# Convolution taps loaded as one row and repeated over the partitions by TensorE

## The edit

- The taps are loaded once, as a row of 6 KB into partition 0 of a tile that VectorE has set to zero. TensorE multiplies the tile by a matrix of ones, in three products of 512 columns, so that each of three PSUM banks holds the row on all partitions: two products behind the first 10 warm-up products (12 before), the third behind the turning of x, where the four warm-up products stood.
- VectorE makes the weights of k, v and q, in this order, from the PSUM banks; GpSimd makes none.
- c is a load of its own, on ScalarE's queue; ScalarE and VectorE read it there.
- The load of second moves from ScalarE's queue to SyncE's, behind first; the taps go on ScalarE's queue behind x and c, once the tile is cleared.
- TensorE waits for q's weights ahead of the products of k with itself (bank 6 holds q's taps until then).

```diff
-WARM = (12, 4, 12)
+WARM = (10, 0, 12)
+TAP_BANKS = (6, 5, 4)
-FIRST, N_FIRST = columns([("ident", P), ("wmod", 2 * D), ("c", 1)])
+FIRST, N_FIRST = columns([("ident", P), ("wmod", 2 * D)])
...
@@ sync
                 sp.dma_start(first[:], a["first"]).then_inc(s("first_loaded"), 16)
-                n = TAPS * D
-                for k in (1, 2, 0):
-                    sp.dma_start(taps[:, n * k:n * k + n], bass.AP(a["taps"].tensor, n * k, [[0, P], [1, n]])).then_inc(s(f"taps{k}_loaded"), 16)
+                sp.dma_start(second[:], a["second"]).then_inc(s("second_loaded"), 16)
                 sp.dma_start(third[:], a["third"]).then_inc(s("third_loaded"), 16)
...
@@ tensor
                 busy(WARM[0])
+                def repeat_taps(k):
+                    n = TAPS * D
+                    pe.wait_ge(s("taps_loaded"), 16)
+                    pe.matmul(bank[TAP_BANKS[k]], constants[:, 0:P], taps[:, n * k:n * k + n], start=True, stop=True).then_inc(s("taps_repeated"), 1)
+                repeat_taps(1)
+                repeat_taps(2)
                 pe.wait_ge(s("first_loaded"), 16)
                 pe.wait_ge(s("silu_ready"), 1)
...
+                repeat_taps(0)
                 busy(WARM[1])
...
+                pe.wait_ge(s("wtap0_ready"), 1)
                 for n in range(2):
                     pe.wait_ge(s("k_ready"), n + 1)
...
                 convolve(2, bank[4]).then_inc(s("v_made"), 1)
-                pe.wait_ge(s("wtap0_ready"), 1)
                 pe.wait_ge(s("k_ready"), 2)
...
@@ scalar
                 act.dma_start(tiles(x)[:, 2:4, :], a["x"][:, 2:4, :]).then_inc(s("x_high_loaded"), 16)
-                act.dma_start(second[:], a["second"]).then_inc(s("second_loaded"), 16)
+                act.dma_start(c_vector[:], a["c"]).then_inc(s("c_loaded"), 16)
+                act.wait_ge(s("taps_cleared"), 1)
+                act.dma_start(taps[0:1, :], a["taps"]).then_inc(s("taps_loaded"), 16)
                 ln_exp_table(act)
-                act.wait_ge(s("first_loaded"), 16)
-                act.activation(silu[:, 1:2], first[:, FIRST["c"]], ACT.Exp, scale=-1.0).then_inc(s("c_exp"), 1)
+                act.wait_ge(s("c_loaded"), 16)
+                act.activation(silu[:, 1:2], c_vector[:], ACT.Exp, scale=-1.0).then_inc(s("c_exp"), 1)
...
@@ gpsimd
-                pool.wait_ge(s("second_loaded"), 16)
-                for k in (2, 0):
-                    pool.wait_ge(s(f"taps{k}_loaded"), 16)
-                    pool.tensor_tensor(wtap4[:, k], bc(wqkv[:, k], 1, TAPS), taps4[:, k], ALU.mult).then_inc(s(f"wtap{k}_ready"), 1)
                 pool.wait_ge(s("first_loaded"), 16)
+                pool.wait_ge(s("wtap0_ready"), 1)
                 pool.tensor_copy(identb[:], ident).then_inc(s("identb_ready"), 1)
...
@@ vector
+                dve.memset(taps[:], 0.0).then_inc(s("taps_cleared"), 1)
                 dve.wait_ge(s("x_low_loaded"), 16)
...
                 dve.wait_ge(s("second_loaded"), 16)
-                dve.wait_ge(s("taps1_loaded"), 16)
-                dve.tensor_tensor(wtap4[:, 1], bc(wqkv[:, 1], 1, TAPS), taps4[:, 1], ALU.mult).then_inc(s("wtap1_ready"), 1)
+                for n, k in enumerate((1, 2, 0)):
+                    dve.wait_ge(s("taps_repeated"), n + 1)
+                    repeated = bank[TAP_BANKS[k]].rearrange("p (t d) -> p t d", t=TAPS)
+                    dve.tensor_tensor(wtap4[:, k], bc(wqkv[:, k], 1, TAPS), repeated, ALU.mult).then_inc(s(f"wtap{k}_ready"), 1)
```

More of the change, by code:

```diff
@@ L175, in build @@
         taps, wtap, X = early[:, 0:n], early[:, n:2 * n], early[:, 2 * n:]
-        taps4, wtap4 = (t.rearrange("p (k t d) -> p k t d", k=3, t=TAPS) for t in (taps, wtap))
+        wtap4 = wtap.rearrange("p (k t d) -> p k t d", k=3, t=TAPS)
         qst, kst = (t.bitcast(BF16).rearrange("p (h t) -> p h t", h=FH) for t in (early[:, 0:FH * T // 2], early[:, FH * T // 2:FH * T]))
@@ L227, in build @@
         mixed, mixb, mixsq = sb("mixed", T), sb("mixb", T), sqk
+        c_vector = sb("c_vector", 1)
         silu, modF, crep = sb("silu", 4), sb("modF", 2), sb("crep", P)
@@ L1123, in _ @@
                 steps.link(dve.reciprocal(silu[:, 3:4], silu[:, 2:3]))
-                dve.tensor_tensor(silu[:, 0:1], silu[:, 3:4], first[:, FIRST["c"]], ALU.mult).then_inc(s("silu_ready"), 1)
+                dve.tensor_tensor(silu[:, 0:1], silu[:, 3:4], c_vector[:], ALU.mult).then_inc(s("silu_ready"), 1)
                 dve.wait_ge(s("rstd_ready"), 1)
@@ L1531, in arrange @@
     for b in range(CORES):
-        first = put(FIRST, N_FIRST, ident=np.eye(P), wmod=wm[:, 0:2].reshape(D, 2 * D), c=f["c"][b][:, None])
+        first = put(FIRST, N_FIRST, ident=np.eye(P), wmod=wm[:, 0:2].reshape(D, 2 * D))
         xb = np.ascontiguousarray(f["attn_hidden_states"][b].reshape(NT, P, D).transpose(1, 0, 2))
-        cores.append(dict(shared, first=first, x=xb))
+        cores.append(dict(shared, first=first, x=xb, c=np.ascontiguousarray(f["c"][b][:, None])))
     return cores
```

## What the kernel has to compute

```python
mod = (silu(c) @ wmod).reshape(8, 6, 1, -1)           # sa, ca, ga, sb, cb, gb
h = layernorm(x) * (1 + ca) + sa
x = x + ga * attn(h)
h = layernorm(x) * (1 + cb) + sb
x = x + gb * ffn(h)

def attn(h):
    # short_conv: 4 causal taps per feature, y[t] = sum_d w[:, 3 - d] * x[t - d], then silu
    q = short_conv(h @ Wq.T, qconv_w)
    k = short_conv(h @ Wk.T, kconv_w)
    v = short_conv(h @ Wv.T, vconv_w)
    beta = sigmoid(h @ Wb.T)
    delta = delta_rule(q, k, v, beta)                 # chunks of 32 tokens, a scan over 16 chunks
    paths = (fir(v, 3 taps), fir(v, 63 taps), delta, v)
    gates = softmax over paths of mlp(h, statistics of the paths), floored
    return rms_norm(sum(gates * paths)) @ Wo.T
```

## Where the time went without the edit

| | before |
|---|---|
| time, median of 3 runs | 137.01 us (136.2 to 137.28) |
| the profiled execution's own time | 135.21 us |
| its span on the slowest core, core 0 | 133.4 us (130.8 to 133.4 over the cores) |
| mean granted TensorE clock, core 0 | 0.703 |
| busy: PE, PEld, DVE, ACT, POOL | 97.1, 72.0, 89.1, 56.6, 43.5 us |
| load of first, 192.5 KB | 5.8 us from issue to landing |
| loads of taps, three of 256 KB | 7.9 us from issue to landing (median) |
| load of second, 289 KB | 6.0 us from issue to landing |

### One profiled run, no edit

How to read it: one execution, slowest core, us unless ns; L and a number is a source line. 1 busy time by engine, 2 the same in 40 slices (tenths; PEclk the granted TensorE clock), 3 DMA queues, 4 the chain that set the end, 5 groups by cost and what they waited for, 6 DMA issues and landing times.

```text
span 133.4 us, 4106 instructions; the slowest of 8 cores (130.8 to 133.4 us)
## 1 busy us (share of the span) xinstructions
PE 97.1 (73%) x1696; PEld 72.0 (54%) x1696; DVE 89.1 (67%) x308; ACT 56.6 (42%) x135; POOL 43.5 (33%) x78
## 2 busy tenths in 40 slices
PE   6969999993551857483395799654368779699993
PEld 6858754572551745452373586444245659535672
DVE  0360599999999653238949848885759795961641
ACT  3080401692002245151482386377341423289940
POOL 5018030007998988999910000000000920000000
PEclk9995999999555555555555555555555786999998
DMA  4999998329000000000000011270330000000011
GB/s 99 170 237 294 250 187 289 59 43 222 18 5 5 0 5 7 0 7 5 0 0 5 2 39 24 60 157 20 78 70 0 2 0 5 0 0 0 5 39 39
DMA packets 11842, 8.16 MB, mean 61 GB/s; under 512 B 8432, under 2 KB 10960, under 8 KB 11600
## 3 DMA queue, kind: packets, MB, share of 16 engines
q1 hardware_dynamic: 11536, 7.48, 23.6%
q10 hardware_dynamic: 288, 0.43, 1.4%
HBM read 6.60 MB, written 1.34 MB: 60 GB/s over the span
## 4 chain that ended last, share of the span: by engine, by line
DVE 43%; PE 39%; issue 7%; DMA 4%; ACT 4%; SPq 0%; DVEq 0%
DMA first<-in_first 4%; PE psum L671 4%; DVE mx_tile L1353 4%; PE psum L499 4%; PE psum L598 3%; PE psum L573 3%; PE psum L608 3%; PE psum L745 2%; PE psum L776 2%; PE psum L555 2%; DVE prod L1281 2%; PE psum L695 2%; PE psum L582 2%; PE psum L769 2%; DVE e L1259 2%
## 5 line engine op out<-in xcount | busy, mean ns | idle before, releaser
L1102 POOL TENSOR_TENSOR base<-h,fourth 128x512 f32<-128x512 f32 x1 | 1.3, 1264 | 36.3 <-DVE h L1320 36.3
L469 PE MATMUL psum<-constants 128*128 128x128 f32 x66 | 10.9, 335 | 1.1 <-POOL constants L1020 1.1
L469 PEld LDWEIGHTS psum<-constants 128*128 128x128 f32 x66 | 10.3, 244 | 1.6 <-POOL constants L1020 1.1
L1353 DVE TENSOR_REDUCE mx_tile<-psum 128x2 f32<-128x512 f32 (+4 forms) x16 | 9.9, 648 | 1.3 <-PE psum L695 1.3
L695 PE MATMUL psum<-early 96*128 96x128 bf16 (+3 forms) x41 | 6.8, 291 | 3.6 <-DVE mx_tile L1353 2.4
L542 PE MATMUL psum<-shared 96*32 96x16 f32 x256 | 4.0, 215 | 7.2 <-DMA shared<-v_padded 3.7
L1002 ACT ACTIVATE shared<-psum 128x512 f32<-128x512 f32 (+1 forms) x16 | 8.2, 569 | 1.3 <-PE psum L745 1.2
L359 ACT ACT_TABLE_LOAD x6 | 7.7, 1283 | 1.7 <-PEq L1542 1.7
L573 PE MATMUL psum<-S,WU 32*32 32x32 f32 x120 | 5.0, 246 | 4.1 <-DVE S L1229 3.7
L542 PEld LDWEIGHTS psum<-shared 96*32 96x32 f32 x256 | 3.8, 155 | 7.5 <-issue 7.5
L582 PE MATMUL psum<-uC,kC 32*32 32x32 f32 x120 | 4.9, 244 | 3.5 <-DVE uC L1221 3.3
(11 more groups left out here) (249 smaller groups left out, 276.4 us busy)
## 6 DMA issues: line engine op xcount, KB each, us to landing
shared<-in_toep SPq DMA_DIRECT2D x1, 1536.0 KB, 15.2
fourth<-in_fourth SPq DMA_DIRECT2D x1, 1098.0 KB, 17.2
early<-in_taps SPq DMA_DIRECT2D x3, 256.0 KB, 7.9
shared<-v_padded SPq DMA_DIRECT2D x1, 768.0 KB, 5.3
third<-in_third SPq DMA_DIRECT2D x1, 711.5 KB, 12.1
early<-qk_slots SPq DMA_DIRECT2D x3, 192.0 KB, 3.5
qk_slots<-parts SPq DMA_DIRECT2D x4, 96.0 KB, 1.9
second<-in_second ACTq DMA_DIRECT2D x1, 289.0 KB, 6.0
```

Of the source, the lines that this page charges most:

```text
L469: pe.matmul(bank[to][:, 3 * P:], constants[:, 0:P], constants[:, 0:P], start=True, stop=True)
L1353: dve.tensor_reduce(mx3[:, t - 1, ns[0]:ns[-1] + 1], bank[MAX_BANKS[i]][:, 0:keys * len(ns)].rearrange("p (m k) -> p m k", k=keys), AX, AL ...
```

## A guess before measuring

Up to the triangular inverse one chain bounds: first, normed x, convolution of k, VectorE's work. Convolution starting 0.5 us earlier plus 1.3 from full clock gives 1.8, less 0.2 for slow repeats: 1.6 us saved, 135.4 us (134.2 to 137.3).

## On the chip

The kernel now needs 3.0% more time.

| | before | after |
|---|---|---|
| time, median | 136.6 us (135.47 to 137.28, 4 runs) | 140.3 us (139.82 to 140.7, 4 runs) |
| ratio after to before | | 1.030 (95% interval 1.025 to 1.035) |
| spans of the eight cores, profiled execution | 130.8 to 133.4 us | 134.9 to 138.0 us |
| median core's span | 132.0 us | 135.7 us |

The change made the kernel 3% slower. Ratios compare the fast runs of each kernel alone, and as every run of the kernel with the taps put back had cores at a mean granted clock of 0.66 or less, its time is given as measured and called open.

What follows compares the result with a forecast made beforehand.

Steps and rivals of the forecast that it cites:

- the row should have landed near 5.65 us: Loads at the start: the taps' row, 6 KB in place of 768, lands about when ten warm-up products end.
- The slower case that it named: Row issued near 2.8 lands at 8.6, modulation starts at 10.4 not 7.9, about 139.5 us; slower by over 1%: chance 0.13.
- The clock, predicted to stay up: TensorE ahead of the modulation: two repeats of 0.89 us fill its wait from 6.56 to 7.9, ending near 7.6.
- The term of 1.3 us for a convolution at half clock: Convolution of k on TensorE: 4.93 us on the chain, 3.6 at full clock, so low clock costs about 1.3 us.
- neither first nor c would come later: Loads at the start: first, with fewer bytes beside it, and c should not come later; no size given.
- VectorE's weights fit: VectorE: k's weights, 0.69 us, ready by the convolution's start near 9.9; the other two, from GpSimd, fit under it.
- everything behind the convolution only moves with it: Behind VectorE's work on k: a saving ahead of it moves everything behind, with no transfer at a fixed time between.

## Afterwards

### Why the prediction was wrong

Forecast was a gain of 1.6 us, to 135.4 us; measured was 140.3 us against 136.6, a ratio of 1.030.

**The main cause.** The taps' row, although it is 6 KB in place of 768, landed at 7.2 to 9.1 us. Its one packet started only after 109 to 128 of the 128 packets of second and 10 to 109 of those of third, two loads of 289 and 711.5 KB on the other queue (on the slowest core 128 and 93), and TensorE, whose program has two repeats of the row ahead of the modulation and all that follows, waited for it (3.52 us on the slowest core). When the loads from second on were held back until the row had landed, and nothing else was changed, the repeats began at 5.2 to 6.0 us in place of 7.2 to 9.1, the convolution of k ended at 12.9 to 14.2 us in place of 16.0 to 18.7 us, and the loss was gone: the kernel took 0.990 (0.984 to 0.997) of the time of the kernel before, and over all runs 136.8 us against 136.87.

**The step that failed: the row should have landed near 5.65 us.** The prediction put it there by its bytes, 6 KB in place of 768, and named no price for the load. The chain shows 6.09 us from issue to landing on the slowest core, more than the 5.76 us that the 192.5 KB of first had taken before. The packet itself took 0.23 to 1.15 us; most of the rest was the wait, 2.7 to 5.1 us from the end of the issue to the packet's start.

**The slower case that it named came true, in part by luck.** That case had the row take the 5.76 us of first, land at 8.6 us and bring about 139.5 us. The row landed at 8.59 on the slowest core, and the time was 140.3. But 5.76 us was borrowed from a larger load and not worked out from a wait behind second and third, and the case left out the clock: the modulation began at 12.42 us and not at 10.4, and the loss against the 136.6 us measured was 3.7 us and not 2.5.

**The clock, predicted to stay up, fell.** The prediction let the repeats fill TensorE's idle time. The repeats came too late for that. The wait grew from the 1.3 us before to 3.5 on the slowest core, and the clock fell to 0.50 during it: two repeats took 2.84 to 3.78 us where 1.8 were forecast. With 22 warm-up products in place of 10 TensorE was busy longer, the two repeats took 1.88 to 1.98 us, and from their beginning to the end of the convolution it was 7.0 us in place of 8.8 on the median core. The convolution ended only 0.9 us earlier there, since the repeats began 0.9 us later. So the low clock is worth 1.8 us on that stretch; the late row itself moved the beginning of the repeats by 2.3 us, to 8.0 from the 5.7 us with the loads held back, and brought the low clock with it.

**The term of 1.3 us for a convolution at half clock was one core's, and it came by another way.** The prediction counted 1.3 us as won once the convolution ran at full clock. The profile page is that of the slowest core, where the convolution stood at 4.93 us on the chain. The chain of core 4 of the kernel before reads:

```profile
9.31 0.89 PE psum L469 x8
10.21 3.46 PE psum L499 x16
```

On the seven other cores the convolution took 3.46 to 3.78 us already. On cores 2, 3 and 7 the low clock fell on the four warm-up products ahead of it (1.71 us in place of 0.89). After the change it took 3.46 on all, worth 1.5 us on core 0 and at most 0.3 on the others. That was not the forecast mechanism, a filled wait that keeps the clock up: the wait grew, and the half clock fell on the first two repeats instead, on some cores on the modulation too, and was over by 10.8 to 14.6 us, ahead of the convolution on every core. What was won on core 0 was paid there. Cores 3 and 7 of the kernel before ended it nearly as late as core 0 (15.14 and 15.13 against 15.30), so removing all of the term on core 0 would hardly have moved the slowest core.

**That neither first nor c would come later held.** First landed 3.6 us after its issue on the slowest core in place of 5.8, and the normed x was there at 6.77 us. This gain lay off the path, since TensorE's modulation stood behind the repeats. Putting the modulation ahead of all repeats did not bring it back, though: 139.99 us, a ratio of 1.030, because TensorE then waited behind the modulation and the repeats took 4.54 us at half clock on one of its slower cores; the convolution ended 0.6 us earlier on the median core.

**That VectorE's weights fit held.** On the slowest core it made the weights of k and v at 13.25 to 14.52 us, ahead of the convolution at 15.22, and those of q at 15.26 to 15.95, beside it.

**That everything behind the convolution only moves with it held for most of the loss.** The end of the convolution moved by 2.9 us on the median core (13.9 to 16.7) and 3.4 on the slowest; the spans moved by 3.7 and 4.6. From the convolution's end to the span's end the kernel before took 117.9 to 118.5 us, the kernel after 118.1 to 119.4. In the stage where VectorE takes the maxima of the attention scores five cores before had a stretch of 10.2 us at a granted clock of 1.00 where the others, and all cores after, had 3.4 us before the clock fell; from the start of its first maximum to that of its last that stage took 15.0 to 15.1 us on those five and 16.3 to 17.0 us on the others and after the change. What decides between the two was not tested.

### What to carry to other kernels

A small load can be as late as the large ones beside it, even on another issuing queue, as this row of 6 KB was: look at the landing times of the loads around it, not at its bytes, and issue or hold the large ones so that the small one that the chain needs goes ahead. Do not put work that waits for such a load at the front of an in-order engine, least of all of TensorE, where the wait cost twice here, once as idle time and again in the clock. And before a term of a sum is read off the page of the slowest core, see whether the same rows of the other cores show it.

### What the runs showed that was not expected

- With the row issued ahead of the other loads on its queue and repeated from partition 0 alone, TensorE was busy and slow: on four cores the four records of 512 columns took 3.78 us right behind the warm-up, on all eight the convolution behind took 5.4 to 6.4 us, and the last rise of the granted clock to 1.00 ahead of the convolution's end came only at 16.1 to 18.5 us. That contracting over one partition is what kept it low was not separated from the later c.
- A granted clock of 1.00 in the stretches ahead of the first clock record of a trace is not a measured one. On core 6 of that kernel a stretch reads (busy us and instructions of PE, PEld, DVE, ACT, POOL, then granted clock, DMA share, GB/s)

```profile
7.00:8.00 1.00, 1.00 (x2) 0.34 (x2) 0.38 (x3) 0.63 (x4) 0.00 (x0) 1.00 1.00 273
```

  while the records in it last as long as at 0.50, and its first clock record is the rise to 1.00 at 17.5 us. The same holds for the first warm-up products of the kernel before: 24 records in 5.46 us, where 24 take 2.84 us later on.
